# Spectral convolution and Haar soft threshold: the last two groups' sums in place, and scaling issued ahead of the threshold

## What was changed

Two things are changed. In every step VectorE now issues `scale(step + 1)` before `soft(step - 1)` instead of after it. And the second and fourth group of each batch lose their last two items (`NEAR = 2`): the DMA round trip of what remains of those groups is scheduled two steps earlier (load and combination in `end + 4` and `end + 5` instead of `end + 6` and `end + 7`, and in `end + 37` and `end + 38` instead of `end + 39` and `end + 40`), and the means of the two items left out are combined on partition 0 by three VectorE operations on 512 elements, `couple_upper` in step `end + 7` and `couple_near` in step `end + 39`. The inverse units of the second half wait for `couple_near` in place of the last threshold.

```diff
@@ -11,6 +11,7 @@
 EMB, ORDER = 33, 64
 UNITS = CH // 2
 ITEMS = P // 4
+NEAR = 2
 EDGE = P + 2
 NET = 2 * SIDE + 4 * ORDER + 4
 PAD = 2 * SIDE
@@ -116,7 +117,7 @@
     load_at, turn_at = {}, {}
     for b in range(BATCH):
         end = last_forward_step(b)
-        for n, last_item in enumerate((end - 11, end + 4, end + 22, end + 37)):
+        for n, last_item in enumerate((end - 11, end + 4 - NEAR, end + 22, end + 37 - NEAR)):
             load_at[last_item + 2] = (b, n)
             turn_at[last_item + 3] = (b, n)
     return load_at, turn_at
@@ -227,6 +228,9 @@
         edge_ready = sem("edge_ready")
         edge_back = sem("edge_back")
         side_step = sem("side_step")
+        upper_step = sem("upper_step")
+        near_step = sem("near_step")
+        near_ready = sem("near_ready")
         split_ready = sem("split_ready")
         turned_ready = sem("turned_ready")
         cols_psum = sem("cols_psum")
@@ -295,13 +299,15 @@
 
                 h, part = divmod(n, 2)
                 a = 2 + part * 2 * (ITEMS // 2)
-                e = 2 * ITEMS if part else a + 2 * (ITEMS // 2)
+                e = 2 * (ITEMS - NEAR) if part else a + 2 * (ITEMS // 2)
                 return coef[0:1, h, block, a:e, :, :].rearrange("p g c r -> p g (c r)"), e - a
 
             def load_edge(b, n):
                 h, part = divmod(n, 2)
-                sp.wait_ge(thresholded, b * 2 * ITEMS + (h * (ITEMS + 1) + (ITEMS // 2, ITEMS - 1)[part]))
+                sp.wait_ge(thresholded, b * 2 * ITEMS + (h * (ITEMS + 1) + (ITEMS // 2, ITEMS - 1 - NEAR)[part]))
                 after(sp, edge_back, 32 * (4 * b + n))
+                if n == 0:
+                    after(sp, near_ready, b)
                 if n == 1:
                     sp.wait_ge(coarse_ready, b + 1)
                 if n == 2:
@@ -521,7 +527,7 @@
                 if h == 0:
                     act.wait_ge(split_ready, b + 1)
                 else:
-                    act.wait_ge(thresholded, (b + 1) * 2 * ITEMS)
+                    act.wait_ge(near_ready, b + 1)
                 act.wait_ge(edge_back, 32 * (4 * b + 2 * h + 2))
                 after(act, cols_psum, v - 1)
                 nc.scalar.copy(turned[:, v % 2, :, :, :].rearrange("p c b (g r) -> p c (b g) r", r=2),
@@ -634,13 +640,32 @@
                 V.tensor_copy(coarse[0], pair_sum[:, :, :]).then_inc(ready, 1)
 
             def combine_edge(b, n):
-                rows_n = 2 * (ITEMS // 2 - n % 2)
+                rows_n = 2 * (ITEMS // 2 - n % 2 * (1 + NEAR))
                 dve.wait_ge(edge_loaded, 32 * (4 * b + n + 1))
                 V.tensor_tensor(edge[0:rows_n, 2, :], edge[0:rows_n, 0, :], edge[0:rows_n, 1, :], ALU.add)
                 V.tensor_tensor(edge[0:rows_n, 3, :], edge[0:rows_n, 0, :], edge[0:rows_n, 1, :], ALU.subtract
                                 ).then_inc(edge_ready, 1)
 
+            near = [coef[0:1, 1, m, 2 * (ITEMS - NEAR):2 * ITEMS, :, :].rearrange("p g c r -> p (g c r)") for m in range(NBLK)]
+            near_sum = edge[0:1, :, :].rearrange("p a n -> p (a n)")[:, 0:NEAR * 2 * 2 * CH]
+
+            def couple_near(b):
+
+                dve.wait_ge(thresholded, (b + 1) * 2 * ITEMS)
+                V.tensor_tensor(near_sum, near[0], near[1], ALU.add).then_inc(near_step, 1)
+                V.tensor_tensor(near[1], near[0], near[1], ALU.subtract).then_inc(near_step, 1)
+                dve.wait_ge(near_step, 2 * b + 2)
+                V.tensor_copy(near[0], near_sum).then_inc(near_ready, 1)
+
             side = [coef[0:1, :, m, 0:2, :, :].rearrange("p h g c r -> p h (g c r)") for m in range(NBLK)]
+            upper = [coef[0:1, 0, m, 2 * (ITEMS - NEAR):2 * ITEMS, :, :].rearrange("p g c r -> p (g c r)") for m in range(NBLK)]
+
+            def couple_upper(b):
+
+                V.tensor_tensor(near_sum, upper[0], upper[1], ALU.add).then_inc(upper_step, 1)
+                V.tensor_tensor(upper[1], upper[0], upper[1], ALU.subtract).then_inc(upper_step, 1)
+                dve.wait_ge(upper_step, 3 * b + 2)
+                V.tensor_copy(upper[0], near_sum).then_inc(upper_step, 1)
 
             def couple_sides(b):
 
@@ -657,13 +682,20 @@
                     if step == last_forward_step(b) + 3:
                         dve.wait_ge(edge_back, 32 * (4 * b + 1))
                         couple(b, lambda: dve.wait_ge(coef_ready, (b + 1) * 2 * UNITS), coarse_step, coarse_ready)
+                if step + 1 in item_at:
+                    scale(item_at[step + 1])
                 if step - 1 in item_at:
                     soft(item_at[step - 1])
-                if step + 1 in item_at:
-                    scale(item_at[step + 1])
                 for b in range(BATCH):
+                    if step == last_forward_step(b) + 7:
+                        dve.wait_ge(edge_back, 32 * (4 * b + 2))
+                        dve.wait_ge(thresholded, b * 2 * ITEMS + ITEMS - 1)
+                        couple_upper(b)
+                    if step == last_forward_step(b) + 39:
+                        dve.wait_ge(edge_back, 32 * (4 * b + 4))
+                        couple_near(b)
                     if step == last_forward_step(b) + 8:
-                        dve.wait_ge(edge_back, 32 * (4 * b + 2))
+                        dve.wait_ge(upper_step, 3 * b + 3)
                         couple(b, lambda: dve.wait_ge(thresholded, b * 2 * ITEMS + ITEMS + 1), split_step, side_step)
                         couple_sides(b)
                 if step in edge_turn_at:
```

## The computation

```python
def layer0(x):                        # k: 64 separable filters hx * hy
    y = irfft2(rfft2(x, s=(512, 512)) * rfft2(k, s=(512, 512)) / 512, s=(512, 512))[..., :256, :256]
    return y + x * bias[:, None, None]

def layer1(x):                        # v, tau: [2, 1, 1, 256, 256], conv_w: [2, 64, 64]
    f1 = haar2d(x)                    # Haar transform of rows and columns
    acc = 0
    for i in range(2):
        f4 = einsum('bchw,oc->bohw', f1 * v[i], conv_w[i])
        acc = acc + sign(f4) * relu(abs(f4) - tau[i])
    return haar2d(acc, inverse=True) + x

out = layer1(layer0(x))
```

## Where the time went without the edit

| | before |
|---|---|
| median of 3 runs | 1953.01 us (1951.02 to 1967.5) |
| profiled execution: its time, its span | 1963.61 us, 1961.8 us |
| mean granted TensorE clock, share of full speed | 0.979 |
| busy: TensorE matmul | 1828.5 us, 93% |
| busy: VectorE | 1494.9 us, 76% |
| busy: ScalarE | 1475.3 us, 75% |
| busy: GpSimd | 1259.7 us, 64% |
| chain that ended last | TensorE 70%, VectorE 12%, DMA 7%, issue 7% |

### Its profile

How to read it: one execution, slowest core, us unless ns; L and a number is a source line. 1 busy time by engine, 2 the same in 40 slices (tenths; PEclk the granted TensorE clock), 3 DMA queues, 4 the chain that set the end, 5 groups by cost and what they waited for, 6 DMA issues and landing times.

```text
span 1961.8 us, 45506 instructions
## 1 busy us (share of the span) xinstructions
PE 1828.5 (93%) x16912; PEld 1694.6 (86%) x16912; DVE 1494.9 (76%) x1886; ACT 1475.3 (75%) x2564; POOL 1259.7 (64%) x772
## 2 busy tenths in 40 slices
PE   5989998899989999899998999989998999988879
PEld 4889997799979999889987999879997999977767
DVE  3435668799966767899994677879996667789978
ACT  2666777788857777788885777878885777778866
POOL 1335888766745676876782666786664576687850
PEclk9999999999999999999999999999999999989989
DMA  6998775577777888567777888757777788824347
GB/s 191 278 267 235 223 223 152 155 219 221 233 245 235 246 257 247 158 199 230 216 227 241 247 249 258 217 153 229 216 227 256 226 256 246 252 98 157 120 139 244
DMA packets 291512, 426.18 MB, mean 217 GB/s; under 512 B 25888, under 2 KB 159584, under 8 KB 291296
## 3 DMA queue, kind: packets, MB, share of 16 engines
q1 hardware_dynamic: 291296, 423.27, 71.1%
HBM read 287.67 MB, written 134.48 MB: 215 GB/s over the span
## 4 chain that ended last, share of the span: by engine, by line
PE 70%; DVE 12%; issue 7%; DMA 7%; ACT 2%; SPq 1%; POOL 1%; DVEq 0%; ACTq 0%; POOLq 0%
PE ps L442 11%; PE ps L402 9%; PE ps L451 9%; PE ps L393 9%; PE ps L429 7%; PE ps L415 7%; PE ps L392 5%; PE ps L404 5%; PE ps L430 5%; PE ps L459 5%; DMA toep_y<-taps_dram 3%; DVE mixed L600 3%; DVE mixed L607 2%; DVE cols L616 2%; DVE conv L592 1%
## 5 line engine op out<-in xcount | busy, mean ns | idle before, releaser
L685 POOL TENSOR_TENSOR rest<-conv,parts 128x512 f32<-128x512 f32 x256 | 404.9, 1582 | 475.9 <-ACT parts L493 441.7
L692 POOL TENSOR_TENSOR mixed<-mixed,t_sb 128x1024 f32<-128x1024 f32 x256 | 524.4, 2048 | 156.3 <-ACT mixed L517 154.5
L607 DVE SCALAR_TENSOR_TENSOR mixed<-mixed,signs 128x1024 f32<-128x1024 f32 x256 | 424.2, 1657 | 4.0 <-POOL mixed L692 3.8
L592 DVE SCALAR_TENSOR_TENSOR conv<-img,bias_sb,ps 128x256 f32<-128x256 f32 x512 | 222.4, 475 | 194.4 <-PE ps L404 175.0
L393 PE MATMUL ps<-toep_x,img 128*128 128x128 f32 x2048 | 337.5, 277 | 9.2 <-DMA toep_x<-taps_dram 6.0
L699 POOL TENSOR_TENSOR coef<-mixed 128x512 f32<-128x512 f32 x256 | 341.9, 1335 | 3.5 <-DVE mixed L607 3.5
L442 PE MATMUL ps<-mix,spec 64*128 64x128 f32 x4096 | 303.6, 288 | 37.1 <-DVE mixed L600 31.2
L402 PE MATMUL ps<-toep_y,rows 128*128 128x256 f32 x1024 | 311.4, 386 | 19.9 <-DVE conv L592 13.8
L600 DVE TENSOR_TENSOR mixed<-ps,v_sb 128x1024 f32<-128x1024 f32 x256 | 310.3, 1212 | 7.8 <-PE ps L442 7.8
L442 PEld LDWEIGHTS ps<-mix,spec 64*128 64x128 f32 x4096 | 255.4, 191 | 69.1 <-issue 36.2
L451 PE MATMUL ps<-inv_half,turned 128*128 128x128 f32 x2048 | 279.1, 281 | 33.6 <-DVE cols L616 22.1
(11 more groups left out here) (48 smaller groups left out, 2845.3 us busy)
## 6 DMA issues: line engine op xcount, KB each, us to landing
toep_y<-taps_dram SPq DMA_DIRECT2D x256, 256.0 KB, 4.6
conv_dram<-conv SPq DMA_DIRECT2D x256, 256.0 KB, 5.2
img<-in_x SPq DMA_DIRECT2D x128, 512.0 KB, 5.5
done<-conv_dram SPq DMA_DIRECT2D x214, 256.0 KB, 5.0
out<-done SPq DMA_DIRECT2D x214, 256.0 KB, 4.8
img<-in_x SPq DMA_DIRECT2D x128, 256.0 KB, 4.2
toep_x<-taps_dram SPq DMA_DIRECT2D x128, 256.0 KB, 4.1
toep_x<-taps_dram SPq DMA_DIRECT2D x128, 128.0 KB, 3.7
```

Of the source, the lines that this page charges most:

```text
L607: V.scalar_tensor_tensor(mixed[:, k % 3, :], mixed[:, k % 3, :], 0.0, signs[:, k % 2, :], ALU.max, ALU.mult).then_inc(soft_ready, 1)
L685: G.tensor_tensor(rest[:, :], conv[:, u % 2, :, :].rearrange("p c w -> p (c w)"), parts[:, u % 2, 0, :], ALU.subtract).then_inc(rest_ready, 1)
L692: G.tensor_tensor(v, v, t_sb[:, h * ITEMS + q, :].unsqueeze(2).to_broadcast([P, 16, CH]), ALU.subtract).then_inc(diff_ready, 1)
```

## Measured

New time over old: 1.0155, so slower.

| | before | after |
|---|---|---|
| median (4 runs each) | 1953.94 us | 1989.99 us (1985.31 to 1991.62) |
| ratio, 95% interval | | 1.0155 (1.013 to 1.0179) |
| profiled execution: its time, its span | 1963.61 us, 1961.8 us | 1988.42 us, 1986.6 us |
| mean granted clock | 0.979 | 0.979 |
| busy: TensorE, VectorE | 1828.5, 1494.9 us | 1833.6, 1501.3 us |

The change made the kernel slower: the ratio is 1.0155, and the two medians are 36 us, or 1.8%, apart (the runs of before spread from 1951.02 to 1967.5 us). The profiled execution of before was about 10 us above its median, so the two traces differ by 24.8 us and not by 36.

A forecast was written before the change was run, and what follows sets the result against it. TensorE was taken to bound the steps where all three streams run, with time to win where it starves; 20 + 16 + 8 = 44 us, cut to 41 for overlapping waits, gave 1912 us, range 1886 to 1938.

The forecast's parts named there:

- nothing would change in the steps where all streams run: Steps with all three streams, 380 to 550 us: TensorE bounds them, busy 169.74 of 170 us; no gain expected.
- scaling first would release the next mixing sooner: Next mixing released about one threshold sooner; TensorE waits 31.2 us for scaling; with item-only steps at batch ends, 8 us gained.
- The sum of gains: Whole kernel: 20 us at batch ends, 16 at second-half starts, 8 from scaling first; 44 us, cut to 41.
- The prediction's strongest way to the other side: VectorE's later threshold delays GpSimd's additions, scaling waits 0.2 us in 256 items, fetch waits eat gains: near 1985 us; slower 0.04.
- At the batch ends: VectorE's 4.89 and 2.66 us waits mostly vanish against 1.8 us of added operations: some 5 us in four batches, 20 us.
- At the second halves' start: Inverse's start after the 6.93 us fetch wait: 3 us gained in each of three batches, 7 in the last, about 16.
- 36 forecast: Gains forecast from the earlier round trips: 20 us at batch ends and about 16 us at second-half starts.

## Afterwards

### Why the prediction was wrong

The prediction was 1912 us, faster by 2%; measured were 1989.99 us beside 1953.94 before, slower with a ratio of 1.0155.

**The main cause.** Issuing the scaling ahead of the threshold closes a loop over VectorE and GpSimd, and this loop sets the length of the steps that no forward unit makes longer. Only three buffers hold scaled items, so scaling waits for GpSimd's addition of the item three back; that addition needs its threshold, which is now issued only after the scaling before. In the last batch's second half the loop reads: scaling, 1.15 us until the threshold starts; threshold, 2.55 us; addition, 1.29 us, and some 0.2 us of hand-over: 5.16 us per item, where a step had taken 4.08 us. Over 27 of these items the traces differ by 23.2 us (139.9 against 116.6), of 24.8 us between the spans. The order alone, without the change of the means, took 2003.46 us beside 1959.59 us (ratio 1.0227); with the old order put back, the changed kernel took 1946.96 us (0.9936). With a fourth buffer for the last 31 items and the new order kept, it took 1961.23 us, and the step was 4.08 us again. The order costs time ahead of these items too: with the order alone, the trace came to the first of the 27 items 12 us later than before (1781.42 against 1769.35 us). In the full change the means hide that part: alone they brought the trace there 15 us earlier (1754.52).

**Why the loop is so long.** The threshold takes 1.22 us when GpSimd leaves it alone. In the new step GpSimd's subtraction starts 0.43 us ahead of it, and the threshold ends only 1.08 us after the subtraction has ended, 2.55 us in all. With the subtraction of the last 31 items cut to an eighth (the rest left out) the threshold took 1.22 us, the step 3.82 us and the kernel 1952.49 us beside 1956.56 us for the kernel before on the same chip, with the three buffers and the wait on them unchanged. With a third buffer of signs, by which the subtraction starts earlier, the threshold took 1.70 us, the step 4.31 us and the kernel 1970.01 us. So the wait alone does not cost this much: the buffers tie the steps together, and the subtraction stretches what is tied. No run kept the threshold at 2.55 us without the wait. The Trainium skill, page "SBUF — State Buffer", sections "SBUF: two separate sides" and "Who interferes with whom", says that a VectorE instruction with two SBUF inputs and a GpSimd instruction that reads SBUF exclude each other, and that the one which starts first blocks the other for its whole length. The traces agree: the threshold (two SBUF inputs) did nearly all of its 1.22 us in the 1.08 us after the subtraction's end; where it started first, with the fourth buffer, it was the subtraction that grew, from 1.90 to 2.88 us; and scaling, which reads one input from PSUM, took 1.20 to 1.23 us in all 256 items of each kernel. The kernel before shows it over all its 256 thresholds: 147 started while a GpSimd operation ran, and each of them ended 1.07 to 1.17 us after that operation, however long it had left; the 109 others took 1.21 or 1.22 us.

**Step by step.** That nothing would change in the steps where all streams run held: TensorE was busy 170.00 of 170 us between 380 and 550 us, and those steps, 5.9 to 6.5 us each, leave enough room for the loop of 5.16 us.

That scaling first would release the next mixing sooner, and gain 8 us, is the step that failed, in its sign. TensorE's wait for scaling grew from 31.2 to 51.0 us (to 46.2 us with the order alone). The sum of gains looked at what scaling releases and not at what scaling itself waits for; the order alone lost 44 us.

The prediction's strongest way to the other side named just this delay, of GpSimd's additions and then of scaling, put it at 0.2 us in each of 256 items, near 1985 us, and gave a slower kernel a chance of 4%. The mechanism was right and the place and size were not: 1.08 us in each of the last batch's steps and nothing in the full ones. Its sum does not come out either: 0.2 us in 256 items is 51 us, which with the gains eaten gives 2004 us, so that 1985 lies close to the measured 1989.99 by luck. The direct wait, 0.27 us, was near the figure; what was missed is the threshold held up by the subtraction, for which the trace of before had the evidence: the same threshold at 1.21 us in one step of the last batch and 2.09 us in the next.

At the batch ends 5 us each were to be gained, 20 us in all, and this term was far too large. Both waits in the first batch, 4.89 and 2.66 us, did go, but the steps did not get shorter. The two steps that had held the waits took 18.1, 16.9 and 17.5 us in the first three batches before, 17.1 us each in the changed kernel and 16.7 us each with the old order put back. The three added operations took 2.38, 1.75 and 0.42 us in the changed kernel's first batch, not 1.8 together, and in the next step the sum and the difference of the halves grew from 0.48 and 0.28 us to 1.99 and 1.36; VectorE worked without a pause from 355.39 to 375.74 us. That these operations ate the gain was argued from their lengths and not tried. The nine steps just ahead of these two took 48.8, 52.2, 52.9 and 52.1 us in the four batches, against 45.3, 49.2, 47.7 and 49.2 before and 45.5, 48.5, 48.5 and 48.5 with the old order. In the first batch the steps among them in which only items ran went from 3.5 to 4.6 us each to 5.0 to 5.4; the trace shows the same wait for the addition there, and the loop as their cause is read from it, as the fourth buffer did not cover these items.

At the second halves' start 3 us in each of three batches and 7 us in the last were to be gained. From the last scaling of a batch to the first of the next it took 40.5, 41.1 and 41.2 us, against 43.0, 40.8 and 42.8 before; with the old order 41.4, 38.9 and 38.6. In the last batch the first inverse unit of the second half followed the last threshold 8.1 us later instead of 11.5, with either order. So the means gained 11 of these 16 us with the old order, and the new order takes some of it back. Altogether the means alone were worth 12.6 us (1959.59 to 1946.96), of 36 forecast.

Which of the two engines comes first in a step was read from the traces of each kernel; no run set it by itself, for example by delaying one engine alone.

### What to carry to other kernels

Before moving an operation ahead of another on one engine, follow what the moved one waits for, through every ring of buffers, back to the one it passed: if that chain comes round in one step, its sum is a floor for the step, and it binds where the other engines' steps are short, in the tail and between batches. Take for each link the longest time that the trace shows for it, not the mean, when another engine's operation can fall beside it. Here one more buffer for the last 31 items undid the loss in those items without touching the order (113.3 us over 27 of them, 139.9 without it and 116.6 before).

### What was not expected of the hardware

A VectorE operation with two SBUF inputs and a GpSimd operation on SBUF hardly overlap: whichever starts second ends about its own length after the first (threshold 1.08 us after the subtraction's end, alone 1.22). In the last batch the exchange of two VectorE operations moved that cost from GpSimd to VectorE, into the loop: the subtraction fell from 2.39 to 1.90 us and the threshold grew from 1.83 to 2.55. And an operation on one partition can cost far more than its length alone: the sum of 512 elements, two SBUF inputs, took 0.68 us undisturbed and 2.38 us beside GpSimd's subtraction.
